# Relative scores of a causal attention with the head as innermost index

## What was changed

The scratch and the SBUF tiles `qe` and `tr` get the head as innermost index: four heads of one column stand side by side, 16 bytes. The transfers go by 64 rows (`CUT`) in place of 128 and leave out columns beyond the last that a 64-row block needs; in a row, all its columns and heads are now one run, of 1 KB to 4 KB, where each head had a run of its own (512 or 1024 bytes). A store and a load become two each. Mask cells are 64 for each row in place of 128. Columns that no load fills any more are set once to -1e30 by GpSimd at the start. ScalarE's copy now writes `qe`, and VectorE's addition reads `tr`, with a step of four elements. The counts of matmuls, copies and additions stay.

```diff
-PITCH = S + P
+CUT = 64
+CUTS = P // CUT
+PITCH = S + CUT
...
-        mask = sb("mask", [P, P])
+        mask = sb("mask", [P, CUT * HH])
...
-        qe = sb("qe", [P, 4, HH, S])
-        tr = sb("tr", [P, G, HH, P + S])
+        qe = sb("qe", [P, 4, S, HH])
+        tr = sb("tr", [P, G, P + S, HH])
...
-                        rel[p, HH * g:HH * g + HH, :, S:PITCH].rearrange("h (t i) l -> i (h t) l", i=P),
-                        mask[:].unsqueeze(1).to_broadcast([P, HH * IT, P])).then_inc(mask_rows_out[p], 16)
+                        rel[p, g, :, S:PITCH, :].rearrange("(t i) l h -> i t (l h)", i=P),
+                        mask[:].unsqueeze(1).to_broadcast([P, IT, CUT * HH])).then_inc(mask_rows_out[p], 16)
...
-                    sp.dma_start(
-                        rel[p, HH * g:HH * g + HH, P * t:P * t + P, l0:S].rearrange("h i l -> i h l"),
-                        qe[:, n, :, l0:S]).then_inc(qe_out[n], 16)
+                    for r in range(CUTS):
+                        i0, l0 = P * t + CUT * r, S - P * t - CUT * (r + 1)
+                        sp.dma_start(rel[p, g, i0:i0 + CUT, l0:S, :], qe[CUT * r:CUT * r + CUT, n, l0:S, :]
+                                     ).then_inc(qe_out[n], 16)
...
+                if b == 0:
+                    sp.wait_ge(tr_set, 2)
                 for t in range(IT):
-                    i0 = P * t
-                    at = rel[p, HH * g, i0:i0 + 1, S - 1 - i0:S]
-                    src = bass.AP(tensor=at.tensor, offset=at.offset,
-                                  ap=[[PITCH - 1, P], [S * PITCH, HH], [1, P * (t + 1)]])
-                    dst = tr[:, g, :, 0:P] if t == 0 else tr[:, g, :, P:P + S]
-                    sp.dma_start(dst, src).then_inc(tr_in[g], 16)
+                    for r in range(CUTS):
+                        i0 = P * t + CUT * r
+                        at = rel[p, g, i0, S - 1 - i0:S, :]
+                        src = bass.AP(tensor=at.tensor, offset=at.offset,
+                                      ap=[[(PITCH - 1) * HH, CUT], [1, (i0 + CUT) * HH]])
+                        sp.dma_start(tr[CUT * r:CUT * r + CUT, g, P * t:P * t + i0 + CUT, :].rearrange("i j h -> i (j h)"),
+                                     src).then_inc(tr_in[g], 16)
...
             nc.gpsimd.memset(mask[:], MASKED).then_inc(mask_set, 1)
+            for c in (slice(CUT, P), slice(P + S - CUT, P + S)):
+                nc.gpsimd.memset(tr[0:CUT, :, c, :], MASKED).then_inc(tr_set, 1)
             nc.gpsimd.memset(half[:], -0.5).then_inc(half_set, 1)
...
-                            out=T[:, g % 2, hh, c], in0=src[:, k * n:k * n + n], in1=tr[:, g, hh, c],
+                            out=T[:, g % 2, hh, c], in0=src[:, k * n:k * n + n], in1=tr[:, g, c, hh],
...
-                    to = qe[:, n, :, P:S] if f == 0 else qe[:, n, 2 * (f - 1):2 * f, :]
-                    nc.scalar.copy(to, src).then_inc(ring_read, 1)
+                    to = qe[:, n, P:S, :] if f == 0 else qe[:, n, :, 2 * (f - 1):2 * f]
+                    nc.scalar.copy(to.rearrange("p l h -> p h l"), src).then_inc(ring_read, 1)
...
-    rel = nc.dram_tensor("relative_scores", [2, H, S, PITCH], F32).ap()
+    rel = nc.dram_tensor("relative_scores", [2, G, S, PITCH, HH], F32).ap()
```

More of the change, by code:

```diff
@@ L129, in relative_attention @@
         ctx_in = [sem("ctx_in0"), sem("ctx_in1")]
-        er_high = sem("er_high")
+        er_high, tr_set = sem("er_high"), sem("tr_set")
         mask_rows_out = [sem("mask_rows_out0"), sem("mask_rows_out1")]
@@ L185, in rows_out @@
                     n = (2 * g + t) % 4
-                    l0 = S - P * (t + 1)
                     sp.wait_ge(ring_read, FILLS * b + RELATIVE + 3 * g + 1 + 2 * t)
                     after(sp, t_ready, 12 * (b - 2) + 3 * g + 3)
-                    sp.dma_start(
-                        rel[p, HH * g:HH * g + HH, P * t:P * t + P, l0:S].rearrange("h i l -> i h l"),
-                        qe[:, n, :, l0:S]).then_inc(qe_out[n], 16)
+                    for r in range(CUTS):
+                        i0, l0 = P * t + CUT * r, S - P * t - CUT * (r + 1)
+                        sp.dma_start(rel[p, g, i0:i0 + CUT, l0:S, :], qe[CUT * r:CUT * r + CUT, n, l0:S, :]
+                                     ).then_inc(qe_out[n], 16)
             def rows_in(b, p, g):
                 for t in range(IT):
-                    sp.wait_ge(qe_out[(2 * g + t) % 4], 16 * (2 * b + g // 2 + 1))
+                    sp.wait_ge(qe_out[(2 * g + t) % 4], 16 * CUTS * (2 * b + g // 2 + 1))
                 sp.wait_ge(mask_rows_out[p], 16 * (G // 2 if b == 1 and g < G // 2 else G))
                 after(sp, t_ready, 12 * (b - 1) + 3 * g + 3)
+                if b == 0:
+                    sp.wait_ge(tr_set, 2)
                 for t in range(IT):
-                    i0 = P * t
-                    at = rel[p, HH * g, i0:i0 + 1, S - 1 - i0:S]
-                    src = bass.AP(tensor=at.tensor, offset=at.offset,
-                                  ap=[[PITCH - 1, P], [S * PITCH, HH], [1, P * (t + 1)]])
-                    dst = tr[:, g, :, 0:P] if t == 0 else tr[:, g, :, P:P + S]
-                    sp.dma_start(dst, src).then_inc(tr_in[g], 16)
+                    for r in range(CUTS):
[5 more added lines that the diff above has]
+                                     src).then_inc(tr_in[g], 16)
             def scores_ahead(b, p):
@@ L238, in _ @@
             nc.gpsimd.memset(mask[:], MASKED).then_inc(mask_set, 1)
+            for c in (slice(CUT, P), slice(P + S - CUT, P + S)):
+                nc.gpsimd.memset(tr[0:CUT, :, c, :], MASKED).then_inc(tr_set, 1)
             nc.gpsimd.memset(half[:], -0.5).then_inc(half_set, 1)
-            pool.dma_start(qe[:, 0], d["ErR"]).then_inc(er_in, 16)
+            pool.dma_start(qe[:, 0].rearrange("p l h -> p (l h)"), d["ErR"].rearrange("p h s -> p (h s)")).then_inc(er_in, 16)
             nc.gpsimd.memset(vaug[:], 0.0).then_inc(vaug_set, 1)
@@ L318, in scores @@
                 after(dve, tm_ready, 2 * (u - 1))
-                dve.wait_ge(tr_in[g], 16 * IT * (b + 1))
+                dve.wait_ge(tr_in[g], 16 * IT * CUTS * (b + 1))
                 for f in range(3):
@@ L353, in _ @@
             erh = high[:].rearrange("p a b s -> p (a b s)")
-            nc.vector.tensor_copy(erh, qe[:, 0].rearrange("p h s -> p (h s)")).then_inc(er_high, 1)
+            nc.vector.tensor_copy(erh, qe[:, 0].rearrange("p l h -> p (l h)")).then_inc(er_high, 1)
             dve.wait_ge(er_high, 1)
@@ L357, in _ @@
             nc.vector.scalar_tensor_tensor(ErM[:].rearrange("p h s -> p (h s)"), erh.bitcast(F32), lo[:, 1:2],
-                                           qe[:, 0].rearrange("p h s -> p (h s)"),
+                                           qe[:, 0].rearrange("p l h -> p (l h)"),
                                            ALU.mult, ALU.add).then_inc(er_ready, 1)
@@ L437, in relative @@
                     read(b, fill)
-                    after(act, qe_out[n], 16 * (2 * b + g // 2))
+                    after(act, qe_out[n], 16 * CUTS * (2 * b + g // 2))
                     if b == 0 and g == 0:
```

## The computation

```python
def _skew(QEr):
    B, H, R, C = QEr.shape
    padded = jnp.pad(QEr, ((0, 0), (0, 0), (0, 0), (1, 0)))
    reshaped = padded.reshape(B, H, C + 1, R)
    return reshaped[:, :, 1:, :]
...
QEr = jnp.einsum('bhsd,ld->bhsl', q, Er_s)
Srel = _skew(QEr)
QK = jnp.einsum('bhsd,bhtd->bhst', q, k)
attn = (QK + Srel) / math.sqrt(dh)
causal = jnp.tril(jnp.ones((S, S), dtype=bool))
attn = jnp.where(causal[None, None], attn, -jnp.inf)
attn = jax.nn.softmax(attn, axis=-1)
out = jnp.einsum('bhst,bhtd->bhsd', attn, v)
```

## Baseline

| what | value |
|---|---|
| three runs | 726.96, 717.65, 724.86 us |
| median | 724.86 us |
| profiled execution, span | 724.7 us |
| PE busy | 649.0 us (90%) |
| DVE busy | 512.5 us (71%) |
| ACT busy | 385.1 us (53%) |
| POOL busy | 240.3 us (33%) |
| SyncE's queue (q1): packets, MB, share of 16 DMA engines | 88150, 72.71, 33.9% |
| stores to the scratch | 32 of 512 KB, 32 of 256 KB, 8 of mask cells with 512 KB |
| loads from the scratch | 32 of 512 KB, 32 of 256 KB |

### One profiled run, no edit

The page is one execution under the profiler, slowest core; times in us unless marked ns, Lnnn a source line. Parts: engine busy times, 40 slices in busy tenths (PEclk is TensorE's granted clock), DMA queues, the critical chain, the costliest instruction groups (busy, mean ns, idle before and its releaser), DMA issues. The chain is left out here.

```text
span 724.7 us, 11805 instructions
## 1 busy us (share of the span) xinstructions
PE 649.0 (90%) x3584; PEld 410.7 (57%) x3584; DVE 512.5 (71%) x1474; ACT 385.1 (53%) x788; POOL 240.3 (33%) x193
## 2 busy tenths in 40 slices
PE   2879878878879798999999799999999988999997
PEld 2456556556657454545455466666666555565654
DVE  6286786786787678787876577767777664567753
ACT  1556666566566433434335367767677642444442
POOL 5044453453447454323233400000000301444432
PEclk9789999999999879999999999999999985899999
DMA  9889988978998200000000111011310101000000
GB/s 278 258 270 299 324 238 257 291 225 255 283 300 250 85 12 0 2 0 1 0 1 1 37 37 38 13 26 37 111 30 1 30 1 33 1 7 9 15 7 22
DMA packets 88930, 74.05 MB, mean 102 GB/s; under 512 B 4979, under 2 KB 85366, under 8 KB 88870
## 3 DMA queue, kind: packets, MB, share of 16 engines
q1 hardware_dynamic: 88150, 72.71, 33.9%
q0 software_dynamic: 144, 0.52, 0.3%
q10 hardware_dynamic: 576, 0.07, 0.1%
HBM read 34.50 MB, written 30.41 MB: 90 GB/s over the span
## 5 line engine op out<-in xcount | busy, mean ns | idle before, releaser
L1779 PE MATMUL bank<-m_s_xparts,m_s_parts 128*128 128x512 f32 x360 | 126.9, 479 | 1.2 <-PEq L1269 0.9
L259 POOL TENSOR_TENSOR a_Tm<-a_T,a_rowmax 128x512 f32<-128x512 f32 x64 | 95.8, 1497 | 95.4 <-DVE a_rowmax L327 86.6
L1591 DVE SCALAR_TENSOR_TENSOR m_s_gated<-m_s_tanh,bank 128x512 f32<-128x512 f32 x84 | 57.5, 685 | 63.0 <-ACT m_s_tanh L1678 62.9
L876 DVE TENSOR_REDUCE a_nmax<-bank 128x2 f32<-128x512 f32 x128 | 87.7, 696 | 19.1 <-PE bank L1101 17.9
L997 ACT ACTIVATE a_PT<-bank 128x512 f32<-128x512 f32 x128 | 73.5, 611 | 51.6 <-PE bank L1118 51.6
L1678 ACT ACTIVATE m_s_tanh<-bank 128x512 f32<-128x512 f32 x84 | 50.1, 597 | 88.1 <-PE bank L1779 86.7
L1814 PE MATMUL bank<-m_s_hid,m_s_Wd 128*128 128x512 f32 x168 | 94.5, 648 | 0.0
L1779 PEld LDWEIGHTS bank<-m_s_xparts,m_s_parts 128*128 128x128 f32 x360 | 69.2, 199 | 37.7 <-issue 26.8
L327 DVE CUSTOM_DVE_ANT_0 a_T<-bank,a_tr 128x128 f32<-128x128 f32 (+1 forms) x256 | 75.4, 351 | 17.7 <-PE bank L571 16.9
L443 ACT COPY a_qe<-bank 128x512 f32<-128x512 f32 x96 | 54.6, 592 | 36.7 <-PE bank L560 32.2
L1464 POOL TENSOR_TENSOR m_s_hid<-m_s_scaled,m_s_bcS 128x512 f32<-128x512 f32 x32 | 40.8, 1279 | 84.2 <-DVE m_s_scaled L1602 52.5
(11 more groups left out here) (161 smaller groups left out, 1152.7 us busy)
## 6 DMA issues: line engine op xcount, KB each, us to landing
relative_scores<-a_qe SPq DMA_DIRECT2D x32, 512.0 KB, 4.9
a_tr<-relative_scores SPq DMA_DIRECT2D x32, 512.0 KB, 6.4
relative_scores<-a_qe SPq DMA_DIRECT2D x32, 256.0 KB, 4.9
a_tr<-relative_scores SPq DMA_DIRECT2D x32, 256.0 KB, 4.6
a_kmask<-a_kst SPq DMA_DIRECT2D x64, 128.0 KB, 3.9
relative_scores<-a_mask SPq DMA_DIRECT2D x8, 512.0 KB, 7.0
a_ctxT<-in_ctxT_dram SPq DMA_DIRECT2D x16, 128.0 KB, 4.0
out_dram<-X SPq DMA_DIRECT2D x4, 256.0 KB, 2.3
```

The lines of the kernel that those rows point to most:

```text
L259: nc.gpsimd.tensor_tensor(Tm[:, g % 2, :, c], T[:, g % 2, :, c], rowmax[:, g % 2, t, :].unsqueeze(2).to_broadcast([P, HH, P * (t + 1)]), A ...
L876: nc.vector.tensor_reduce(nmax[:, g % 2, f // 2, c:c + QUAD + 1:QUAD], score_bank(u, f)[:].rearrange("p (h j) -> p h j", j=S), AX.X, ALU.m ...
L1591: nc.vector.scalar_tensor_tensor(gated[:, n % 2, :], tanh[:, n % 2, :], 1.0, gate_bank[n % 2][:], ALU.add, ALU.mult).then_inc(gated_ready, 1)
L1779: ins = nc.tensor.matmul(to, parts[:, which, wp, i, :], x[:, xp, :], start=(n == 0), stop=(n == 2))
```

## Forecast, written ahead of the run

The order of steps among VectorE, GpSimd, TensorE and ScalarE was taken as the limit, VectorE most loaded. Store waits and fewer mask cells against GpSimd's fills summed to -4 to +1 us; forecast 721 us, range 712 to 758.

## Timing with the edit

Run time went up by 5.2%.

The changed kernel takes 762.38 us (median, 758.97 to 763.60) against 725.91 us for the kernel before in the same comparison: a ratio of 1.0517 (95% interval 1.0459 to 1.0575), 5% slower. The profiled execution spans 761.5 us. The transfers became as light as intended: SyncE's queue carries 34902 packets in place of 88150 and 62.24 MB in place of 72.71.

The account below looks back on a forecast made before the run.

Parts of the forecast that it names:

- The bound: First attention: the order of steps among VectorE, GpSimd, TensorE and ScalarE sets the 27 us period; lighter transfers off it gain nothing.
- I take it that they keep these times.: ScalarE's copies (593 ns) and VectorE's additions (419 and 284 ns) were assumed to take no longer with a step of 16 bytes.
- The rival: The 16-byte step adds some 6 us each to VectorE and ScalarE a sequence; period 32 or 33 us, about 765 us; chance 0.30.
- The transfers' own sum: Store waits and a little at the start as gains, against GpSimd's fills: -4 to +1 us in all.
- ScalarE's store waits: In the first attention, ScalarE's five waits for stores, at most 2.8 us on the path that lighter transfers could save.
- fills: Two fills by GpSimd at the start, a cost of perhaps 1 to 2 us.
- fewer mask cells: At the start, half the mask cells go out first, a gain called a little, with no size of its own.

## Looking back

### Why the prediction was wrong

**The main cause.** The changed kernel is 5.2% slower because a step of 16 bytes makes the instructions that read and write the relative scores longer, on two engines whose steps set how fast sequences follow each other. With every transfer of the change kept but both accesses as unbroken runs, the kernel took 729.8 us; with the step in VectorE's additions alone 756.5 us, in ScalarE's copies alone 742.6 us, in both 762.4 us. So the additions cost 26.7 us, the copies 12.8 us (two runs of four 8 us, two 16 us), and both together 32.6 us. That this is less than the sum may be because part of the two delays falls together; no run shows why.

**Part of the loss goes with TensorE's clock, for which the prediction had no term.** A sequence took 27.15 us before, at a granted clock of 1.00 (2.4 GHz). In the changed kernel, of four sequences in a row, two were granted 1.00 and took 30.47 and 30.46 us; the other two were granted 0.84 and 0.89 in the mean and took 32.00 and 32.47 us. In the first of these the clock was 0.50 (1.2 GHz) from 112 to 116 us, after TensorE had been busy for 2.06 us of the 4 us before. So a sequence is 3.3 us longer at the same clock, and the other 0.8 us of the mean of 4.1 us goes with the clock. With the step in the copies alone a sequence took 28.38 us at 1.00 and 29.66 or 29.79 us at 0.94; with the step in the additions alone four in a row were granted 0.89 and took 30.6 to 30.8 us. No run holds the clock fixed, so this split is read from traces and not shown by an experiment.

**The bound was read rightly.** The prediction held that the transfers were off the path, although the DMA engines were busy 0.84 to 0.86 of the time, since no engine waited for a load. Bytes on SyncE's queue fell by 14% and packets by 60%, and with the accesses unbroken the normalizations of one sequence and the next, in the middle of the stage, stand 27.15 us apart (107.87 to 135.02 us), to the hundredth as before (106.59 to 133.74 us).

**The step that failed: "I take it that they keep these times."** The prediction took 593 ns for the copy and 419 and 284 ns for the additions, from rows in which all was contiguous, into a kernel in which it isn't. Measured were 1128 ns, and 622 and 376 ns over the whole run. From 128 to 256 columns an addition grows by 246 ns, 1.92 ns a column, where it grew by 135 ns, 1.05 ns a column. The Trainium skill states in "SBUF — State Buffer", section "Door 1: The DMA port swizzle", that SBUF lines are 16 bytes and that full bandwidth needs two or more hits in a line. The runs agree: with a step of four elements each line is hit once, with a step of two (8 bytes) twice, and the additions then took 419 and 284 ns again and the kernel 730.3 us. The copy, at 646 ns, still paid 9%. The Trainium skill also states, in "Vector Engine (DVE) Microarchitecture Reference", section "5.2 Measured stream behaviour on trn2", that a port keeps its full rate only for runs of two or more adjacent words of 4 bytes. VectorE's reads at a step of two, which have no adjacent words, took the 419 and 284 ns of contiguous ones here, so the measurement differs from that rule.

**The rival was right in kind and near in size.** The prediction priced the other side at 765 us, by one more pass over each column on both engines, and 762.4 us came. The copy met its price (0.54 us more, 0.5 us forecast). The additions were over-priced: 203 and 92 ns more, which is 16 x (0.203 + 0.092) = 4.7 us a sequence in place of 6. The period became 31.4 us (mean of four), not 32 to 33. That the time came so near is in part luck: the lower clock, which the price did not hold, made up for some of it, by an estimate from the sequences above 8 x 0.8 = 6 us. The chance of 0.30 for it was too low, and the range ended at 758 us, 4 us short. No row of the trace spoke for an access with such a step being free; this deserved the larger weight, or a range that held the rival's own time.

**The transfers' own sum, -4 to +1 us, came out too low.** By themselves they cost 3 to 4 us (ratio 1.0059, 1.0010 to 1.0108). The sum took ScalarE's store waits, 2.8 us, as the most that could be gained; its low end, at which the forecast of 721 us stands, asks for more gain than that, with at least 1 us of fills against it; only over 2 us from fewer mask cells would give it, and the prediction called that a little. With unbroken accesses the store waits grew, from 3.4 to 9.7 us in the whole run, while twice as many transfers left SyncE's queue 15 us of slack in 160 where it had 77. They did not lengthen the sequences in the middle, though, which kept their 27.15 us. At the start, GpSimd's two fills of `tr` take 0.95 us each ahead of the reciprocal deviation that VectorE waits for: its first normalization began at 6.40 us in place of 5.25, and the first addition 1.2 us later. That is the 1 to 2 us of the forecast, but nothing of it is left soon after: the third sequence is normalized at 54.17 us, 54.14 before, and the fourth at 79.44 us, 79.43 before. The time went elsewhere: the next sequence took 28.43 us at a granted clock of 0.94, 27.16 us at 1.00 before, and the end of the first attention made the rest. Its last additions to the residual stand 1.0, 2.9, 3.9 and 3.9 us later than before (192.81, 221.30, 239.81 and 251.00 us). Between the second and the third VectorE waits 1.02 and 2.74 us for `tr`, which it never did before. What cost the 1.8 us ahead of that is not shown.

### What to carry to other kernels

A layout is paid on every side that touches it: one that gives transfers longer runs can break the runs of the engines, and engine time on the path outweighs transfer time off it. Before an index is moved innermost, ask which step in bytes each engine's instruction gets, and price the ones that the profile has never shown with that step by a measurement; here a step of 8 bytes, which two heads side by side would give, kept nearly all of the engines' rate (additions as before, the copy 9% longer), and one of 16 bytes did not. And fewer bytes in twice as many transfers moved load to the queue that issues them: its slack fell from 77 to 15 us in 160. Where engines are slowed, TensorE's granted clock is worth a look too: part of the loss here goes with it.

### What the runs showed that was not expected

With the transfers of the change and unbroken accesses, SyncE's queue came near its limit: in one stretch of 25.0 us (128.4 to 153.4 us) its rows in the timeline (start us, us, instructions) add up to 23.3 us of issuing, at a median of about 0.6 us for each transfer, of 64 to 256 KB.

```profile
128.38 4.26 SPq L193 DMA_DIRECT2D relative_scores<-a_qe  x6
132.80 2.40 SPq L211 DMA_DIRECT2D a_tr<-relative_scores  x4
135.30 2.59 SPq L181 DMA_DIRECT2D a_kmask<-a_kst  x4
137.99 2.47 SPq L193 DMA_DIRECT2D relative_scores<-a_qe  x4
140.62 2.40 SPq L211 DMA_DIRECT2D a_tr<-relative_scores  x4
143.12 2.46 SPq L193 DMA_DIRECT2D relative_scores<-a_qe  x4
145.75 6.10 SPq L211 DMA_DIRECT2D a_tr<-relative_scores  x8
151.89 0.58 SPq L236 DMA_DIRECT2D a_ctxT<-in_ctxT_dram  x1
```

The step of 16 bytes costs ScalarE and VectorE differently. A written step doubles ScalarE's copy, 1128 - 593 = 535 ns for 512 columns or 1.04 ns a column; a read step in one of the two operands of VectorE's addition, the other one coming from PSUM, costs 0.87 ns a column (1.92 - 1.05).
